# A graph-attention and mixture-of-experts kernel: batches routed one by one, and expert quads from step 12 instead of 13

### What is the reference?

```python
# attention, per graph (x is normalised first; W 128x128)
h = layernorm(x) @ W
s = h @ (a1 + a2)
logits = where(adj > 0, leaky_relu(s)[:, None], NEG)
x = x + elu(softmax(logits) @ h)
# experts (xf: tokens x 128, W1[e] 128x512, W2[e] 512x128)
xf = layernorm(x)
top_w, top_i = top_k(xf @ Wg + bg, 2)
w_dense = sum(one_hot(top_i, 8) * softmax(top_w)[..., None])
for e in range(8):
    out += w_dense[:, e:e+1] * (gelu(xf @ W1[e] + b1[e]) @ W2[e] + b2[e])
x = x + out
```

### What was edited?

Every batch is now a routing group of its own; before, the batches 6 to 13 went in pairs. ZONE is 12 instead of 13. The phases change: before, 6, 8, 10, 12, 14 and 16 batches released the quads up to 5, 9, 13, 17, 21 and 25 (exclusive); now 5, 7, 8, 9, ..., 14, 15 and 16 batches release the quads up to 3, 5, 7, 9, ..., 19, 23 and 25. The registers with a quad's row and expert are loaded phase by phase. POOL scatters all outputs up to quad 2(t-12) ahead of the rows of step t, where it was up to 2(t-13)-1 before, none in step 19, and up to 11 in step 20. `plan` runs interleaved with `choice` in a step. The last adjacency load stands among the quads' loads. PE does the logits in front of the second quad's first chunk, and DVE copies them after the scaling of the mask. The rows for the padding are computed once, after the last step, instead of in the later phases. The scan over a group is one instruction.

```diff
@@ -41,11 +42,13 @@
     def sure(batches):
         return -(-(K * batches * G * N - E * (QUAD - 1)) // QUAD)
 
-    EARLY = [6, 8, 10, 12, 14, NB]
+
+
+    EARLY = [(5, sure(5))] + [(b, sure(b - 1)) for b in range(7, NB - 1)] + [(NB - 1, sure(NB - 1)), (NB, sure(NB))]
     FULL = sure(NB)
     HALVES = FULL - (-(K * T - E * (HALF - 1)) // HALF) - FULL * QUAD // HALF
     NQ = HALVES + (K * T - FULL * QUAD - (HALVES - FULL) * HALF) // P + E - 1
-    PHASES = [(b, 0 if k == 0 else sure(EARLY[k - 1]), sure(b)) for k, b in enumerate(EARLY)] + [(NB, FULL, HALVES), (NB, HALVES, NQ)]
+    PHASES = [(b, 0 if k == 0 else EARLY[k - 1][1], end) for k, (b, end) in enumerate(EARLY)] + [(NB, FULL, HALVES), (NB, HALVES, NQ)]
 
     def tiles(unit):
         return TILES if unit < FULL else TILES // 2 if unit < HALVES else 1
...
@@ -54,9 +57,9 @@
         return tiles(unit) * P
 
 
-    ZONE = 13
+    ZONE = 12
     STEPS = NB + 5
-    LOADED = [(0, 1)] + [(q, min(q + 4, NQ)) for q in range(1, NQ, 4)]
+    LOADED = [(start, end) for _, start, end in PHASES[:-2]] + [(q, min(q + 4, NQ)) for q in range(FULL, NQ, 4)]
     ROW = D + 2
     TOKEN, SECOND = D, D + 1
     assert N == P and D == P and NB % 2 == 0 and H % P == 0 and E * C + E <= P
...
@@ -241,8 +244,7 @@
         HEAD, SOFT = 3, 10
 
 
-        ALONE = 6
-        GROUPS = [(j, j + 1) for j in range(ALONE)] + [(j, j + 2) for j in range(ALONE, NB - 2, 2)] + [(NB - 2, NB - 1), (NB - 1, NB)]
+        GROUPS = [(j, j + 1) for j in range(NB)]
 
         def wait(eng, semaphore, value):
             if value > 0:
...
@@ -298,7 +300,9 @@
             return next((k for k, (start, _) in enumerate(LOADED) if start == quad), None)
 
         def register_of(quad):
-            return 0 if quad == 0 else 1 + (quad - 1) // 4 % 2 * 4 + (quad - 1) % 4
+
+            k, start = next((k, start) for k, (start, end) in enumerate(LOADED) if quad < end)
+            return k % 2 * 4 + quad - start
 
         def column(t, reg, c):
             return t[:, bass.ds(reg, 1), c:c + 1].rearrange("p o c -> p (o c)")
...
@@ -313,11 +317,15 @@
             sp.dma_start(w_gate[:], Wg).then_inc(const_in, 16)
             sp.dma_start(b_gate[:], bg.partition_broadcast(P)).then_inc(const_in, 16)
 
+            def load_adjacency(t):
+                wait(sp, mask_made, t - RING + 1)
+                sp.dma_start(adj_ring[:, t % RING], adj_dram[t]).then_inc(adj_in[t % RING], 16)
+
             for t in range(NB):
                 wait(sp, mv_made, t - XS + 1)
                 sp.dma_start(some(x_all, t), x_dram[t]).then_inc(x_in[t % XS], 16)
-                wait(sp, mask_made, t - RING + 1)
-                sp.dma_start(adj_ring[:, t % RING], adj_dram[t]).then_inc(adj_in[t % RING], 16)
+                if t < ZONE + RING:
+                    load_adjacency(t)
                 for e in pair(t - 2):
                     wait(sp, w_low, e - WR + 1)
                     sp.dma_start(w_raw[:, e % WR], W1[e]).then_inc(w_in[e % WR], 16)
...
@@ -333,17 +341,20 @@
                     sp.dma_start(rows_dram[E * REGION:E * REGION + SPARE * QUAD, :].rearrange("(e p t) c -> p e (t c)", p=P, t=TILES),
                                  pad[:, 0:SPARE].rearrange("p e t c -> p e (t c)")).then_inc(spare_out, 16)
 
-            start_at = [sp.alloc_register(f"row_at{i}") for i in range(9)]
-            of_expert = [sp.alloc_register(f"weights_of{i}") for i in range(9)]
+            start_at = [sp.alloc_register(f"row_at{i}") for i in range(8)]
+            of_expert = [sp.alloc_register(f"weights_of{i}") for i in range(8)]
             for r in range(WR):
                 sp.wait_ge(w_out[r], 16 * E // WR)
             for i in range(NQ):
                 phase = phase_of(i)
                 batches, first_quad, _ = PHASES[phase]
-                if i == FULL - 1:
+                late = ZONE + RING + (i - 2 * LOADS + 1) // 2
+                if i >= 2 * LOADS - 1 and i % 2 == 1 and late < NB:
+                    load_adjacency(late)
+                if i == FULL - 2:
 
                     sp.wait_ge(pad_made, 1)
-                    sp.wait_ge(experts_known, len(PHASES))
+                    sp.wait_ge(pads_known, 1)
                     pad_at = [sp.alloc_register(f"pad_at{e}") for e in range(E)]
                     sp.load(pad_at[0:E], pad_row[0:1, 0:E])
                     for e in range(E):
...
@@ -359,6 +370,7 @@
                         sp.wait_ge(spare_out, 16)
                 if load_of(i) is not None:
                     start, end = LOADED[load_of(i)]
+                    sp.wait_ge(experts_known, phase_of(end - 1) + 1)
                     sp.load(start_at[register_of(start):register_of(end - 1) + 1], start_i[0:1, start:end])
                     sp.load(of_expert[register_of(start):register_of(end - 1) + 1], expert_i[0:1, start:end])
                 s = i % LOADS
...
@@ -440,9 +452,7 @@
 
             def rows_before(t):
 
-                if t < ZONE or t == STEPS - 2:
-                    return 0
-                return iterations(t)[0] - 1 if t < STEPS - 2 else iterations(t)[0] - 3
+                return max(2 * (t - ZONE), 0)
 
             out_next = 0
             for t in range(STEPS):
...
@@ -678,11 +688,8 @@
                 yield from linked(dve.tensor_tensor(member[:, :, 1:m + 1], chosen[:, 0, 0:m].rearrange("p b e -> p e b"),
                                        chosen[:, 1, 0:m].rearrange("p b e -> p e b"), ALU.add))
                 wait(dve, seated, n)
-                w = MOST + 1
-                for e in range(E if m < MOST else 1):
-                    v = [t[:, e, 0:m + 1] if m < MOST else t[:].rearrange("p e b -> p (e b)") for t in (upto, reset, member)]
-                    last = dve.tensor_tensor_scan(v[0], v[1], v[2], 0.0, ALU.mult, ALU.add)
-                last.then_inc(scanned, 1)
+                v = [t[:].rearrange("p e b -> p (e b)") for t in (upto, reset, member)]
+                dve.tensor_tensor_scan(v[0], v[1], v[2], 0.0, ALU.mult, ALU.add).then_inc(scanned, 1)
 
             def choice(n):
 
...
@@ -884,36 +891,39 @@
-                link(dve.tensor_tensor(ends[:], total[:], base[:, 0:E], ALU.add))
-                link(dve.scalar_tensor_tensor(quads_i[:, 0, :], ends[:], float(0 if full else unit - 1), at[:, 0:E], ALU.add, ALU.subtract))
...
+                yield from linked(dve.tensor_tensor(ends[:], total[:], base[:, 0:E], ALU.add))
+                yield from linked(dve.scalar_tensor_tensor(quads_i[:, 0, :], ends[:], float(0 if full else unit - 1), at[:, 0:E], ALU.add, ALU.subtract))
...
-                if not full:
-                    link(dve.tensor_copy(pad_row[:], ends[:]))
...
             def plan_after(n):
                 if n is not None and phase_after(n) is not None:
-                    plan(phase_after(n))
+                    yield from plan(phase_after(n))
+
+            def run(*chains):
+
+                for _ in itertools.zip_longest(*chains):
+                    pass
 
             for t in range(ZONE):
                 n = group_ending(t - 5)
...
@@ -931,9 +941,9 @@
                     pass
                 if n is not None:
                     place(n)
-                plan_after(group_ending(t - 6))
-
-            regs = [dve.alloc_register(f"bias2_of{i}") for i in range(9)]
+                run(plan_after(group_ending(t - 6)))
+
+            regs = [dve.alloc_register(f"bias2_of{i}") for i in range(8)]
             def turned_low(q):
                 if q >= FULL:
                     return
...
@@ -970,17 +980,15 @@
                 n = group_ending(t - 5)
                 copy_y(i - 2)
                 front(t, (0,))
-                copy_logits(t - 5)
                 turned_low(i + 1)
                 find_dest(i + 1)
                 front(t, (1,))
                 scale_mask(t - 2)
+                copy_logits(t - 5)
                 copy_y(following - 2)
                 elu_low(t - 3)
                 elu_high(t - 3)
-                for _ in choice(n):
-                    pass
-                plan_after(group_ending(t - 6))
+                run(choice(n), plan_after(group_ending(t - 6)))
                 turned_low(following + 1)
                 find_dest(following + 1)
                 make_mask(t)
...
@@ -988,6 +996,9 @@
                 if n is not None:
                     place(n)
 
+            link(dve.tensor_tensor(ends[:], total[:], base[:, 0:E], ALU.add))
+            dve.tensor_copy(pad_row[:], ends[:]).then_inc(pads_known, 1)
+            dve.wait_ge(pads_known, 1)
             for i in range(AFTER, NQ + 2):
                 copy_y(i - 2)
                 if i + 1 < NQ:
...
@@ -995,7 +1006,7 @@
                     find_dest(i + 1)
 
                 if i - AFTER < 3:
-                    plan(len(PHASES) - 3 + i - AFTER)
+                    run(plan(len(PHASES) - 3 + i - AFTER))
             dve.wait_ge(gap_exp, 1)
             link(dve.tensor_scalar(gate[:, 1, :], gap[:], 1.0, None, ALU.add))
```

(48 more changed lines are left out.)

### What did one profiled run look like?

How to read it: one execution, slowest core, us unless ns; L and a number is a source line. 1 busy time by engine, 2 the same in 40 slices (tenths; PEclk the granted TensorE clock), 3 DMA queues, 4 the chain that set the end, 5 groups by cost and what they waited for, 6 DMA issues and landing times.

```text
span 474.5 us, 9780 instructions
## 1 busy us (share of the span) xinstructions
PE 367.4 (77%) x2489; PEld 320.6 (68%) x2489; DVE 264.9 (56%) x1283; ACT 284.0 (60%) x665; POOL 293.2 (62%) x317
## 2 busy tenths in 40 slices
PE   4757677688669999999999999889999999950000
PEld 3535555476459898898898899789999988850000
DVE  2687888888865669567477556312111112127691
ACT  2568576656676768768667445424555666655560
POOL 6122567777075237777777777777777777544561
PEclk9898799979888999999999999979999999995555
DMA  5876833333593434654485367299977799908992
GB/s 160 271 242 227 276 106 116 111 95 97 148 309 107 135 113 143 206 165 142 126 251 152 112 212 251 58 331 303 286 207 209 213 303 277 309 28 284 362 358 58
DMA packets 84646, 93.21 MB, mean 196 GB/s; under 512 B 8800, under 2 KB 64256, under 8 KB 84592
## 3 DMA queue, kind: packets, MB, share of 16 engines
q1 hardware_dynamic: 76176, 75.21, 51.6%
q0 software_dynamic: 8416, 17.38, 10.7%
HBM read 62.82 MB, written 29.75 MB: 195 GB/s over the span
## 4 chain that ended last, share of the span: by engine, by line
PE 47%; DVE 20%; DMA 10%; POOL 8%; issue 7%; ACT 3%; SPq 2%; ACTq 0%; POOLq 0%; DVEq 0%
PE bank L1176 19%; PE bank L1154 8%; DMA y_buf<-y_dram 4%; POOL rows_dram L468 4%; PE bank L1158 4%; PE bank L1160 3%; PE bank L1161 3%; DMA x_all<-in_x_dram 3%; POOL y_dram L437 3%; PE bank L1139 2%; DVE x_all L1007 2%; DVE upto L684 1%; DVE stats L739 1%; PE bank L1081 1%; DVE x_all L840 1%
## 5 line engine op out<-in xcount | busy, mean ns | idle before, releaser
L468 POOL DMA_INDIRECT rows_dram<-pay,row_i x128 | 124.6, 973 | 67.8 <-issue 36.6
L437 POOL DMA_INDIRECT y_dram<-y_sb,dest x135 | 129.4, 959 | 51.0 <-issue 36.0
L592 ACT ACTIVATE act_h<-bank,b_cols 128x512 f32<-128x512 f32 (+2 forms) x212 | 111.1, 532 | 69.4 <-PE bank L1161 41.6
L1176 PE MATMUL bank<-w_now,act_h 128*128 128x128 f32 x1080 | 149.6, 278 | 0.0
L1176 PEld LDWEIGHTS bank<-w_now,act_h 128*128 128x128 f32 x1080 | 142.2, 194 | 7.2
L962 DVE TENSOR_TENSOR y_sb<-bank,b_all 128x512 f32<-128x512 f32 (+2 forms) x53 | 26.4, 497 | 96.6 <-PE bank L1176 83.2
L1158 PE MATMUL bank<-xT_hi,w_now 128*128 128x512 f32 x100 | 47.4, 474 | 11.1 <-issue 10.2
L1154 PE MATMUL bank<-xT,w_small 128*128 128x128 f32 (+1 forms) x224 | 50.0, 320 | 1.9 <-ACT act_h L592 1.8
L1160 PE MATMUL bank<-xT_lo,w_now 128*128 128x512 f32 x100 | 40.6, 406 | 0.4 <-DVE xT_lo L942 0.4
L1161 PE MATMUL bank<-xT_hi,w_now 128*128 128x512 f32 x100 | 40.4, 404 | 0.0
L1154 PEld LDWEIGHTS bank<-xT,w_small 128*128 128x128 f32 x224 | 34.1, 190 | 6.4 <-ACT act_h L592 3.1
(11 more groups left out here) (151 smaller groups left out, 636.8 us busy)
## 6 DMA issues: line engine op xcount, KB each, us to landing
w_now<-in_L_ffn_W_dram SPq DMA_DIRECT2D x53, 256.0 KB, 4.7
w_now<-w_dram SPq DMA_DIRECT2D x25, 512.0 KB, 4.6
y_buf<-y_dram SPq DMA_DIRECT2D x16, 512.0 KB, 5.3
w_small<-in_L_ffn_W_dram SPq DMA_DIRECT2D x28, 256.0 KB, 3.9
xg<-rows_dram SPq DMA_DIRECT2D x25, 260.0 KB
x_all<-in_x_dram SPq DMA_DIRECT2D x16, 256.0 KB, 4.5
adj_ring<-in_adj_dram SPq DMA_DIRECT2D x16, 256.0 KB, 4.0
w_dram<-y_sb SPq DMA_DIRECT2D x8, 512.0 KB, 4.2
```

Source lines behind the costliest of these rows:

```text
L437: pool.indirect_dma_start(y_dram, bass.IndirectOffsetOnAxis(ap=dest[:, q % DESTS, t:t + 1], axis=0), y_sb[:, q % YS, t, :], None).then_inc ...
L468: pool.indirect_dma_start(rows_dram, bass.IndirectOffsetOnAxis(ap=row_i[:, k, j * G + g:j * G + g + 1], axis=0), pay[:, j % SLOTS, g, :], ...
L592: act.activation(act_h[:, i % 2, c, 0:rows_of(i)], bank[5 + c % 2][:, 0:rows_of(i)], ACT.Gelu, bias=column(b1_cols, which_expert, c)).then ...
L1176: last = pe.matmul(bank[out_bank(q)][:, t * D:(t + 1) * D], act_h[:, q % 2, c, t * P:(t + 1) * P], w2_now[:, q % W2S, c * P:(c + 1) * P], ...
```

### What were the times without the change?

| | |
|---|---|
| Time, median of 3 runs (lowest, highest) | 477.04 us (476.29, 479.6) |
| The profiled execution, its span | 476.51 us, 474.5 us |
| Mean granted PE clock of the span | 0.908 |
| Busy: PE, POOL, ACT, DVE | 367.4, 293.2, 284.0, 264.9 us |
| POOL: rows scattered (L468), outputs scattered (L437) | 128 and 135 DMAs, 124.6 and 129.4 us |
| POOL busy in 180-200, 200-220, 220-240 and 240-260 us | 15.12, 15.30, 15.25 and 15.13 us |
| PE busy in 281-302, 302-311 and 311-330 us | 21.00, 6.01 and 19.00 us |
| The same stretches, granted PE clock | 1.00, 0.89 and 0.87 |
| From one quad's last `down` to the next one's, after step 20 (322.36 and 329.16 us) | 6.80 us |
| The longest wait of PE inside the zone, "issue", from 135.14 us | 3.99 us |

### Faster or slower?

The kernel now needs 0.73% more time.

The changed kernel takes 481.0 us (median of 20 runs, 477.94 to 482.91) beside 476.8 us for the kernel before (20 runs, 473.29 to 479.92): a ratio of 1.0073, 95% interval 1.0054 to 1.0092 (the two medians alone differ by 0.9%). It is 0.7% slower by that ratio. The profiled execution took 477.97 us, at the fast end of the changed kernel's runs, so its span of 476.2 us shows only 1.7 us of the 4.2 us between the medians.

A forecast was written before the change was run, and what follows sets the result against it. The prediction took TensorE's order and the full POOL queue to set the pace in steps 13 to 20; 3.6 us lost to waits, 1 us returned by the clock: 477.0 + 2.6, about 479.5 us, range 470 to 485.

The forecast's parts named there:

- TensorE's gain: Steps 13 to 20: some 10 us gained on TensorE, turning into waits before quads 15, 17 and 19.
- entering the zone a step earlier: Zone entry: saves a step of 10.7 us, moves about 6 us of attention work between the quads; gain 4.7 us.
- the logits in the hole before the second quad: TensorE's zone steps: 0.79 us of logits fall into a 1.18 us hole; about 6 us over eight steps.
- The queue's arithmetic: Full POOL queue: six rounds of 20.2 us from 171 us put batch 14's rows at 292, quad 21's turn at 313.4.
- waits before quads 15, 17 and 19: TensorE waits there for rows, using up its gain of some 10 us; 3.6 us are lost.
- a better clock: After the waits before quads 15, 17 and 19: a better clock may return 1 us.
- the sum: Whole kernel: 477.0 + 2.6, about 479.5 us, with the last quads and the combination unchanged.
- The way to a faster kernel: First zone step lacks its 4 us wait, POOL has no hole: batch 14's rows out by 284 us, kernel 470 us.

### Why the forecast of a small loss was right

**The main cause.** The changed kernel is slower because the rows of the tokens leave POOL too late. POOL issues all scatters in program order and is full from 142 us on (16 scatters at 1.26 us, 20.2 us per step). The change puts the outputs of all quads up to 13 ahead of batch 14's rows, where before they went up to quad 8, and up to 15 ahead of the last batch's, where before it was 10. It also makes quads 15, 17 and 19 ask for batches 12, 13 and 14, each a batch more than the counts require; before, quad 19 asked for batch 13. The last rows of batch 14 in POOL's timeline, before and after:

```profile
282.24 0.96 POOL L468 DMA_INDIRECT rows_dram<-pay,row_i  x1 [0.31 <-issue]
...
293.25 0.96 POOL L478 DMA_INDIRECT rows_dram<-pay,row_i  x1 [0.30 <-issue]
```

They leave 11 us later, although TensorE entered the zone 9 us earlier, and now quad 19 needs them. So TensorE waits 14.6 us for loaded rows and not 3.0 us, and the low clock behind two of these waits cost it some 4 us more (from quad 15 to 16 and from 17 to 18 it took 9.1 and 10.1 us, and 7.7 us each where there was no wait). Either half alone takes the loss away: with 16 outputs held back behind the rows the kernel took 475.3 us, and with the phases a batch earlier 474.6 us, both beside 477.8 us for the kernel before in the same runs, where the changed kernel stands at 1.0073 times the kernel before. These 6 us stand between the medians; in the one trace kept of each, the span is 1.2 and 4.2 us shorter than the changed kernel's, whose trace is one of its fastest runs. It takes both halves to make the loss. With both at once the kernel took 474.3 us, no less than with one, within the intervals.

**TensorE's gain was there and bought nothing.** The forecast counted some 10 us: 4.7 us from entering the zone a step earlier, and up to 0.8 us per step from the logits in the hole before the second quad. Measured: the step in the zone fell from 19.7 and 19.0 us by turns to 18.8 us, 0.6 us on the mean, since every step now handles a routing group (with the logits back in their old place each step took 19.7 us, so they alone are worth 0.9 us). In the kernel with the 16 outputs held back and the phases a batch earlier, where TensorE waits for no rows from quad 2 to quad 21, that quad was turned at 298.3 us. The kernel before reached it at 306.8 us (and waited until 309.8), so the gain was 8.5 us. In the changed kernel it went into waits. The kernel with the logits back in their old place bears this out: TensorE was 4.4 us later at quad 12, waited 4.0 us less for rows, was 0.7 us later at quad 19, and over all runs the time was the same (1.0077 and 1.0073 times the kernel before). In the one trace kept of it a longer low clock behind quad 19's wait put the last product 3.7 us later.

**The queue's arithmetic held.** The forecast put the last scatter of batch 14's rows at an end of 292 us, quad 19's turn at 299.8 and quad 21's at 313.4 us. Measured: 294.2 (a start at 293.25 and 0.96 us), 300.90 and 314.56 us. This is what counting operations of a full queue is worth: in the kernel before, 104 scatters from the moment it fills at 172.16 us make 303.2 us, and the last of them, in this line of its timeline, ends at 303.4 us:

```profile
302.46 0.96 POOL L468 DMA_INDIRECT rows_dram<-pay,row_i  x1 [0.30 <-issue]
```

The forecast had 302.2 us there, the end of the scatter before, and so 7.6 us from the last end to the turn instead of 6.4. For the changed kernel the count came within 2.3 us, nearly all of it from batch 7, whose rows began at 142.0 us and not at 140. That quad 19's turn came out within 1.1 us is in part luck: the 2.2 us lost there and the 1.1 us too much in the load (6.7 us from the end to the turn, where 7.8 was taken) have opposite signs.

**The waits began earlier than told.** The forecast named waits before quads 15, 17 and 19; there was a fourth, 2.11 us before quad 13, and 1.75 us before quads 0 and 1. The fourth cost nothing, for POOL's pace set quad 19 anyway.

**Mis-sized: what came back behind the waits.** The forecast gave 1 us for a better clock. Quad 21 to quad 23 took 16.5 us before and 13.6 us after, so 2.9 us came back. The last product began 2.3 us later and the profiled span was 1.7 us longer, while the sum had 2.6: quad 21 1.2 us later than forecast and 1.9 us more given back behind it nearly cancel. The medians differ by 4.2 us. The profiled execution of the changed kernel is one of its fastest, and what makes the others 3 us longer is not seen in any trace. Their granted clocks hint at a part of it: the ten faster of its 20 runs have a mean of 0.915, the ten slower 0.906. Where in the span the clock was lower, and why, stays open.

**The way to a faster kernel didn't open.** It needed the first zone step without its 4 us wait and POOL without a hole. TensorE's wait in that step was 3.2 us, and POOL had its hole, 13.8 us before batch 7's rows (to 142.0 us): the seats of batch 7 are made only at the end of the first, longest zone step. POOL's two long holes, of 10.7 and 14.1 us before the change, are now of 3.9 and 13.8 us.

### What carries over to other kernels?

If one queue issues both the inputs of later work and the outputs of earlier work, count its operations from the moment it is full to the last input, and compare that end, and not the busy share of the busiest engine, with the moment its consumer arrives. Making the consumer faster, or outputs more prompt, then only lengthens its waits. Put the inputs ahead as far as the output buffers allow, and release work as soon as the counts permit. Check the rest of the queue as well: after the inputs came early, the outputs that had been put off (87 scatters) were the next bound, and two fixes together brought no more than one that the runs could tell.

### What did the runs show of the hardware?

A wait costs more than its length, but not every wait does. In the changed kernel TensorE was idle 4.23 us before quad 15 and 2.02 us before quad 19. The stretches of the changed kernel around both (busy us and instructions of PE, PEld, DVE, ACT, POOL; granted clock, DMA share, GB/s):

```profile
255.30:259.40 4.10, 0.00 (x0) 0.00 (x0) 0.47 (x1) 0.00 (x0) 3.10 (x4) 0.94 0.55 148
259.40:262.70 3.30, 3.25 (x14) 2.96 (x15) 0.82 (x2) 2.06 (x3) 2.64 (x3) 0.56 1.00 346
262.70:276.00 13.30, 13.30 (x98) 12.34 (x98) 8.01 (x49) 8.93 (x17) 10.00 (x11) 1.00 0.33 113
...
298.90:300.90 2.00, 0.00 (x1) 0.01 (x1) 0.00 (x0) 0.00 (x0) 1.39 (x3) 1.00 0.91 255
300.90:307.00 6.10, 6.10 (x42) 5.57 (x43) 3.93 (x20) 2.50 (x4) 4.72 (x5) 1.00 1.04 362
```

After the longer wait the granted clock was 0.56 on the mean of 3.3 us: looked at in shorter stretches it was 0.50, the lower of its two levels (1.2 GHz of 2.4 GHz), from 258.9 us, still within the wait, to 262.3 us, and 1.00 from there. After the shorter wait it stayed at 1.00. In the kernel before, the same stretches behind its wait of 2.99 us:

```profile
309.80:318.80 9.00, 9.00 (x43) 8.14 (x44) 1.52 (x3) 2.60 (x4) 6.72 (x7) 0.67 0.99 324
318.80:330.00 11.20, 11.20 (x84) 10.40 (x82) 2.40 (x5) 6.08 (x10) 8.64 (x9) 1.00 1.05 323
```

The 0.67 is again a mean of two levels: the clock was 0.50 from 309.0 us, 2.2 us into the wait, and for 6.0 us behind the turn. So 2.99 us of wait were followed by 6.0 us of work at the lower level, 4.23 us by 2.8, 4.48 us (before quad 17) by 5.1, and in the kernel with the phases a batch earlier 8.19 us by 3.4; waits of 2.02 us and 2.44 us by none. The length of the wait alone doesn't say how long the clock stays down. The Trainium skill, "TensorE: Matmul & The Clock Gate", Part 1, has the clock gate switch between two states, half and full rate, by recent activity; the 0.50 and 1.00 of these stretches agree with that.

POOL's pitch was the other number worth knowing: a scatter of 128 rows occupies it for 0.96 us and the next one starts 0.30 us later, for rows of 520 bytes and for outputs of 512 bytes alike, with DMA busy at 0.33 or at 1.00. It is a cost per operation and hardly moved in any kernel here: from the zone on single scatters took up to 1.5 us, and their means stayed at 0.96 and 0.97 us.
